# Q and K as two fp32r parts in place of three bf16 parts, in a fused attention and feed-forward layer

## The chip, the cores and the metric

One Trainium2 chip, all 8 NeuronCores. Each core works alone on half of the positions of one of the four sequences (core // 2 is the sequence, core % 2 the parity of the positions). Nothing is exchanged between cores. The time is the device time of the slowest core, in microseconds (us), and a kernel is told by the median of its runs. The engines are named as in the profile: PE multiplies matrices (PEld is its loading of weights), DVE is the vector engine, ACT the scalar engine, POOL is GpSimd, SP issues transfers. ACT issues some transfers too (ACTq). PS is PSUM, eight banks of 128 x 512 fp32.

## The reference

```python
q = rope((x @ Wq.T).reshape(b, s, 32, 16))      # x is (4, 512, 512) fp32
k = rope((x @ Wk.T).reshape(b, s, 8, 16))       # 8 K/V heads, each shared by 4 Q heads
logits = q . k / 4, causal; attn = softmax(logits)
x = layernorm(x + (attn @ v) @ Wo.T)
W_i = mean_w_i + mean(|w_i - mean_w_i|) * sign(w_i - mean_w_i)     # i = 1, 2, 3; 1792 x 512
x = layernorm(x + (silu(x @ W1.T) * (x @ W3.T)) @ W2.T)
```

The softmax is peaked (Wq and Wk are eight times the usual size), so the logits are wanted in nearly full fp32 precision.

## The kernel before

The program is written by hand: each engine has its own list of instructions, with a semaphore wait ahead of what needs one. Nothing is scheduled by a tool; the order of the code in each engine's block is the order of the work.

**Projections and rope.** PE multiplies x with Wk, Wq (two halves) and Wv into four PSUM banks (L652 to L671). DVE applies the rotation to K (r = 0) and to the two halves of Q (r = 1, 2) in `rope_product`, into `ra` (L459 to L478).

**Parts.** PE multiplies bf16 faster than fp32, so each of K and Q is split into three bf16 parts: hi = bf16(v) by ACT (L345), rest = v - hi (POOL, L294, or DVE, L486), mid = bf16(rest) by ACT (L349), lo = rest - mid (POOL L296, DVE L489). The product q.k is the sum of six products of parts. They are stacked along the contraction: `Qs` and `Ks` hold six blocks of 16 rows (one block for each pair in `Q_PARTS`, `K_PARTS`, L38 and L39), 96 rows in all, so that one matmul gives the sum. `send_parts` (L206 to L214) brings the parts to their rows by transfers from SBUF to SBUF: `parts` has 128 partitions of 512 elements (partition = dimension x head), the destination 16 partitions of 8 x 512 elements. A part that is used in several blocks is sent several times. There are six transfers for K, six for each half of Q; K and the first half go out from SP (L237 to L240), the second half from ACT (L347, L353, L354), after K has landed (`k_in`, L344). Then SP goes on with the loads of the weights (L241).

**Attention.** It runs in 11 stages (L557, L765), one for each of 8 groups of 4 heads and three more. In stage st the group g1 = st has its first pass: 6 units of logits (`pass1`, L685), whose largest value in each row DVE finds out of PSUM with a mask added (`maximum`, L503; a custom instruction and a read of its result for each head and half). `negM` then holds minus the maximum, 128 queries x 8. The maxima must come into rows 96 and 97 of `Qs`, under which `Ks` holds ones, so that the second pass subtracts them. So `split_max` (L507) makes two bf16 parts of them (`mp`, by a cast, L513, and a subtraction, L515), PE transposes them in the next stage (`turn_max`, L697), DVE copies them out of PSUM (`copy_max`, L521), and ACT sends them (`send_max`, L384, one transfer of 4 KB, semaphore `max_in`). Two stages after the first pass (LAG = 2) the second pass `pass2` (L717) makes transposed logits, ACT takes the exponential (`exp_unit`, L374), PE multiplies with V (`pv`, L728). `pass2` of a group waits for its `max_in` (L710).

**The weights of the feed-forward part.** 21 chunks (7 for each of w1, w3, w2) come in with their means: `base` (kept) and `ring` (3 slots). POOL subtracts (`diff`, L275), ACT takes signs (`sign_abs`, L334) and absolute values with their sum (L337), for odd chunks up to 13 DVE sums the absolute values (`abs_sum`, L455). A slot is refilled once both are done (`load`, L227 to L232). Which chunk is dealt with in which stage is the table `CHUNKS_AT` (L52), on ACT behind the exponentials, on DVE after unit 3. From chunk 4 on, loads wait for the first `max_in` (L243). When both sums are known DVE makes base + coefficient x sign (`make`, L554), ACT and POOL or DVE split it into two fp32r parts (L413, L289, L584), and PE does three fp32r products (`three`, L819).

Of the kernel before, what the change touches and what calls it, by code (L numbers as in the profile page):

```python
# [18 lines left out]
BF16 = mybir.dt.bfloat16  # L19
ALU = mybir.AluOpType  # L20
# [17 lines left out]
Q_PARTS = (0, 0, 1, 1, 0, 2)  # L38
K_PARTS = (0, 1, 0, 1, 2, 0)  # L39
KROWS = len(Q_PARTS) * HD  # L40
MROWS = KROWS + 2
NC = F // P // 2
# [20 lines left out]
def layer(nc, xt, x, wk, wq, wv, wo, ws, bs, cos, sin, ident, identb, mask1, mask2, out):  # L63
# [10 lines left out]
    filled = sem("filled")  # L74
    projected, roped, hi_out, v_out = (sem(n) for n in ("projected", "roped", "hi_out", "v_out"))
    rest_out, mid_out, lo_out = sem("rest_out"), sem("mid_out"), sem("lo_out")
# [3 lines left out]
    max_split, max_turned, max_copied, max_in = (sem(n) for n in ("max_split", "max_turned", "max_copied", "max_in"))  # L80
# [26 lines left out]
    def new(name, shape, dt):  # L107
        return at(name, shape, dt, take(int(np.prod(shape[1:])) * (2 if dt == BF16 else 4)))

    sg13_at = take(2 * NC * CW * 2)  # L110
    sg13 = at("sg13", [P, 2 * NC, CW], BF16, sg13_at)
# [8 lines left out]
    mp = new("mp", [P, 2, GH * QT], BF16)  # L120
    mT = new("mT", [2 * GH * QT, P], BF16)
# [11 lines left out]
    ra, rb = [at("ra0", [P, S], F32, early + 24576)], [at("rb0", [P, S], F32, early + 26624)]  # L133
    base3 = at("base3", [P, NC, CW], F32, early)
    parts_at = early + 28672
    parts = [at(f"parts{i}", [P, 3, S], BF16, parts_at + i * 4096) for i in range(2)]
    XH, XL = (at(n, [P, KT, Q], F32R, parts_at + i * 4096) for i, n in enumerate(("XH", "XL")))

    qs_at = take(NC * CW * 4)
    Qs = at("Qs", [P, NH, Q], BF16, qs_at)  # L140
    base2 = at("base2", [P, NC, CW], F32, qs_at)
    ks_at = take(NC * CW * 2)
    Ks = at("Ks", [P, NKV, S], BF16, ks_at)
    sg2 = at("sg2", [P, NC, CW], BF16, ks_at)
# [12 lines left out]
    Ot = at("Ot", [P, Q], F32, parts_at + 4096 + 3 * S * 2)  # L157
    ring_at = take(RING * CW * 4)
    ring = at("ring", [P, RING, CW], F32, ring_at)
    ra.append(at("ra1", [P, S], F32, sg13_at + (2 * NC - 2) * CW * 2))  # L160
    rb.append(at("rb1", [P, S], F32, sg13_at + (2 * NC - 1) * CW * 2))

    def base(c):
        return (base1, base3)[c // NC][:, c % NC] if c < 2 * NC else base2[:, (c + W2_FIRST) % NC]

    def signs(c):
        return sg13[:, c] if c < 2 * NC else sg2[:, (c + W2_FIRST) % NC]
# [38 lines left out]
    def send_parts(eng, r, part, made):  # L206

        to = Ks[:] if r == 0 else Qs[:, NH // 2 * (r - 1):NH // 2 * r, :].rearrange("p (n i) q -> p n (i q)", i=2)
        if r == 0 and part == 0:
            eng.wait_ge(filled, 2)  # L210
        eng.wait_ge(made, r + 1)
        for n in range(len(Q_PARTS)):
            if (Q_PARTS if r else K_PARTS)[n] == part:
                eng.dma_start(to[HD * n:HD * (n + 1)], parts[r % 2][:, part]).then_inc(k_in if r == 0 else q_in[r - 1], 16)  # L214

    with nc.Block() as block:  # L216

        @block.sync
        def _(sp):
# [17 lines left out]
            for r in range(2):  # L237
                send_parts(sp, r, 0, hi_out)
                send_parts(sp, r, 1, mid_out)
                send_parts(sp, r, 2, lo_out)  # L240
            for c in range(2, NC):  # L241
                if c == RING + 1:
                    sp.wait_ge(max_in, 16)  # L243
# [4 lines left out]
            sp.wait_ge(q_in[1], 96)  # L248
# [4 lines left out]
            sp.wait_ge(max_in, 16 * NKV)  # L253
# [12 lines left out]
        def _(pool):  # L266
            pool.memset(ones[:], 1.0).then_inc(filled, 1)
            pool.memset(Ks[:], 1.0).then_inc(filled, 1)
            pool.memset(V[:], 1.0).then_inc(filled, 1)
            pool.memset(expo[:], -0.5).then_inc(filled, 1)  # L270
            pool.memset(mk1[:, 0:2 * P], 0.0).then_inc(filled, 1)
            def diff(c):
# [19 lines left out]
            for r in (0, 2):  # L292
                pool.wait_ge(hi_out, r + 1)
                pool.tensor_tensor(rb[0][:], ra[0][:], parts[0][:, 0], ALU.subtract).then_inc(rest_out, 1)  # L294
                pool.wait_ge(mid_out, r + 1)
                pool.tensor_tensor(parts[0][:, 2], rb[0][:], parts[0][:, 1], ALU.subtract).then_inc(lo_out, 1)  # L296
                if r == 0:
                    diff(0)
                    diff(1)

# [4 lines left out]
            for c in range(2, 3 * NC - W2_FIRST):  # L305
                diff(c)
# [18 lines left out]
        def _(act):  # L325
# [15 lines left out]
            for r in range(3):  # L341
                act.wait_ge(roped, r + 1)
                if r == 2:
                    act.wait_ge(k_in, 96)  # L344
# [3 lines left out]
                act.wait_ge(rest_out, r + 1)  # L348
                act.activation(parts[r % 2][:, 1], rb[r % 2][:], ACT.Copy).then_inc(mid_out, 1)  # L349
                if r == 1:  # L350
                    sign_abs(0)
                    sign_abs(1)
            send_parts(act, 2, 1, mid_out)  # L353
            send_parts(act, 2, 2, lo_out)  # L354
# [27 lines left out]
            def send_max(g):  # L382
                act.wait_ge(max_copied, g + 1)
                act.dma_start(Qs[KROWS:MROWS, GH * g:GH * (g + 1), :].rearrange("a h q -> a (h q)"), mT[:]).then_inc(max_in, 16)  # L384

            for st in range(STAGES):
                g2, g3 = st - LAG, st - LAG - 1
                todo = CHUNKS_AT.get(st, ())
                if 0 <= g3 < NKV:
# [53 lines left out]
        def _(dve):  # L443
# [15 lines left out]
            def rope_product(r, i):  # L459
# [6 lines left out]
                if i == 0:  # L466
# [3 lines left out]
                    if r == 2:  # L470
                        dve.wait_ge(lo_out, 1)
# [8 lines left out]
            for i in range(3):  # L480
                rope_product(0, i)
            for i in range(3):
                rope_product(1, i)
            dve.wait_ge(hi_out, 2)
            dve.wait_ge(rest_out, 1)
            dve.tensor_tensor(rb[1][:], ra[1][:], parts[1][:, 0], ALU.subtract).then_inc(rest_out, 1)  # L486
            dve.wait_ge(mid_out, 2)
# [446 lines left out]
```

## Time and profile before

| | us |
|---|---|
| median of 3 runs (209.11 to 211.7) | 210.54 |
| span of the profiled execution, slowest core (core 7) | 206.3 |
| spans of all cores | 198.4 to 206.3 |
| first product of the attention (PE L685) | 38.38 |
| first product of the feed-forward part (PE L821) | 130.88 |
| end of the span | 206.3 |

The span runs from the first to the last instruction of a core; the time of a run is measured around the launch. The profiled execution has no time of its own beside its span. The profile page also gives each engine's busy time (PE 156.2, DVE 148.1, ACT 96.5, POOL 114.9 us), in which waits are not counted, and the share of the DMA engines.

### The profile page before, as it was taken

What the parts mean: (1) busy time and instruction counts of PE and PEld (TensorE: products, weight loads), DVE (VectorE), ACT (ScalarE), POOL (GpSimd) and SP (SyncE); (2) the same over time, 40 slices, a digit from 0 to 9 for tenths busy, and PEclk for the clock granted to TensorE, in tenths of its full rate; (3) what the DMA queues carried; (4) which work ended last, traced back from release to release, by engine and by line L of the source; (5) the groups of instructions that cost most, each with busy time, mean ns of one, the idle gap of its engine ahead of it and who ended that gap; (6) DMA issues with size and microseconds to landing.
All of it is one profiled execution on the core that took longest, in us unless ns stands there. A gap on an engine that the chain in (4) does not pass through costs nothing. (4 is left out here: it accounts for less than half of the span.)

```text
span 206.3 us, 2791 instructions; the slowest of 8 cores (198.4 to 206.3 us)
## 1 busy us (share of the span) xinstructions
PE 156.2 (76%) x1006; PEld 108.5 (53%) x1006; DVE 148.1 (72%) x263; ACT 96.5 (47%) x128; POOL 114.9 (56%) x57
## 2 busy tenths in 40 slices
PE   7299930467978959984996816799996999989980
PEld 7037930112334423442443315699996998856750
DVE  0006772499688988897018959949999999999544
ACT  0201343204659738873858774626366625534200
POOL 8002624344085564444047499539999677987511
PEclk9859885555579997999599995599998899999996
DMA  5999999981998990966498982000000000000002
GB/s 84 217 332 309 159 164 183 291 170 21 323 370 229 257 335 16 366 206 245 160 280 286 308 294 102 3 0 0 3 0 0 0 3 0 0 2 5 0 0 102
DMA packets 12159, 30.05 MB, mean 146 GB/s; under 512 B 1648, under 2 KB 5232, under 8 KB 12016
## 3 DMA queue, kind: packets, MB, share of 16 engines
q1 hardware_dynamic: 10128, 28.05, 47.1%
q10 hardware_dynamic: 2016, 1.80, 3.9%
q8 instruction: 8, 0.13, 0.3%
q14 instruction: 7, 0.06, 0.1%
HBM read 26.94 MB, written 0.52 MB: 133 GB/s over the span
## 5 line engine op out<-in xcount | busy, mean ns | idle before, releaser
L275 POOL TENSOR_TENSOR ring<-ring,base 128x1024 f32<-128x1024 f32 x21 | 53.5, 2549 | 47.8 <-DMA ring<-ws 47.7
L554 DVE SCALAR_TENSOR_TENSOR base<-sg,coef,base 128x1024 f32<-128x1024 bf16 x21 | 43.6, 2085 | 0.1
L289 POOL TENSOR_TENSOR WL<-base,WH 128x1024 fp32r<-128x1024 f32 x12 | 34.2, 2853 | 15.1 <-ACT WH L413 7.7
L503 DVE CUSTOM_DVE_ANT_0 masked<-PS,mk 128x256 bf16<-128x256 f32 (+1 forms) x64 | 33.6, 553 | 10.7 <-PE PS L685 10.1
L821 PE MATMUL PS<-XH,WH 128*128 128x256 f32 x112 | 33.7, 301 | 3.4 <-POOL WL L289 1.8
L822 PE MATMUL PS<-XL,WH 128*128 128x256 f32 x112 | 33.2, 296 | 0.0
L823 PE MATMUL PS<-XH,WL 128*128 128x256 f32 x112 | 33.0, 295 | 0.0
L685 PE MATMUL PS<-Ks,Qs 96*128 96x256 bf16 (+1 forms) x64 | 23.0, 410 | 12.3 <-DMA Qs<-parts 10.7
L334 ACT ACTIVATE sg<-ring 128x1024 bf16<-128x1024 f32 x21 | 22.0, 1050 | 17.7 <-POOL ring L275 11.4
L374 ACT ACTIVATE Pt<-PS 128x768 f32<-128x768 f32 (+1 forms) x24 | 20.5, 880 | 14.7 <-PE PS L718 14.1
L821 PEld LDWEIGHTS PS<-XH,WH 128*128 128x128 f32 x112 | 22.9, 205 | 4.3 <-POOL WL L289 2.3
L413 ACT ACTIVATE WH<-base 128x1024 fp32r<-128x1024 f32 x21 | 21.9, 1050 | 6.5 <-DVE base L554 6.5
L822 PEld LDWEIGHTS PS<-XL,WH 128*128 128x128 f32 x112 | 23.0, 206 | 0.0
L823 PEld LDWEIGHTS PS<-XH,WL 128*128 128x128 f32 x112 | 23.0, 205 | 0.0
L717 PE MATMUL PS<-Qs,Ks 98*128 98x512 bf16 (+2 forms) x48 | 18.0, 415 | 2.3 <-ACT Pt L374 1.4
L584 DVE TENSOR_TENSOR WL<-base,WH 128x1024 fp32r<-128x1024 f32 x9 | 19.4, 2155 | 0.1
L685 PEld LDWEIGHTS PS<-Ks,Qs 96*128 96x128 bf16 x64 | 5.6, 107 | 24.4 <-issue 15.5
L303 POOL TENSOR_TENSOR h_parts<-hf,h_parts 128x512 fp32r<-128x512 f32 x7 | 15.6, 2234 | 0.3 <-ACT h_parts L435 0.3
L435 ACT ACTIVATE h_parts<-hf 128x512 fp32r<-128x512 f32 x7 | 4.4, 634 | 23.5 <-DVE hf L625 23.5
L337 ACT ACTIVATE ring<-ring 128x1024 f32<-128x1024 f32 x14 | 14.8, 1057 | 0.4
L728 PE MATMUL PS<-Pt,V 128*32 128x256 f32 (+3 forms) x256 | 14.4, 335 | 0.0
L472 DVE TENSOR_TENSOR ra<-PS,cs 128x512 f32<-128x512 f32 x3 | 2.1, 688 | 17.0 <-PE PS L656 15.6
(75 smaller groups left out, 243.6 us busy)
## 6 DMA issues: line engine op xcount, KB each, us to landing
base<-bs SPq DMA_DIRECT2D x21, 512.0 KB, 7.2
ring<-ws SPq DMA_DIRECT2D x21, 512.0 KB, 6.4
xT<-xt SPq DMA_DIRECT2D x4, 256.0 KB, 9.7
wqT<-wq SPq DMA_DIRECT2D x2, 512.0 KB, 12.7
woT<-wo SPq DMA_DIRECT2D x1, 1024.0 KB, 7.3
Ks<-parts SPq DMA_DIRECT2D x6, 128.0 KB, 8.4
Qs<-parts SPq DMA_DIRECT2D x6, 128.0 KB, 9.2
Qs<-parts ACTq DMA_DIRECT2D x6, 128.0 KB, 8.1
```

The lines of the kernel that those rows point to most:

```text
L275: pool.tensor_tensor(ring[:, c % RING], ring[:, c % RING], base(c), ALU.subtract).then_inc(diff_out, 1)
L289: pool.tensor_tensor(WL[wslot(c)][:], base(c), WH[wslot(c)][:].bitcast(F32), ALU.subtract).then_inc(w_low, 1)
L334: act.activation(signs(c), ring[:, c % RING], ACT.Sign).then_inc(sign_out, 1)
L374: act.activation(dst, src, ACT.Exp, scale=SCALE).then_inc(exped, 1)
L413: act.activation(WH[wslot(c)][:], base(c), ACT.Copy).then_inc(w_high, 1)
L503: least = dve.tensor_tensor_reduce(masked[:, n % 2, c], PS[:, n % 2, c], mk1[:, S - keys:S], -1.0, -MASKED, ALU.add, ALU.min, negM[:, g % ...
L554: dve.scalar_tensor_tensor(out=base(c), in0=signs(c), scalar=coef[:, c // NC:c // NC + 1], in1=base(c), op0=ALU.mult, op1=ALU.add).then_in ...
L584: dve.tensor_tensor(WL[wslot(c)][:], base(c), WH[wslot(c)][:].bitcast(F32), ALU.subtract).then_inc(w_low, 1)
L685: last = pe.matmul(bank[:, keys * i:keys * (i + 1)], Qs[0:KROWS, GH * g + h0 + i, P * t:P * (t + 1)], Ks[0:KROWS, g, 0:keys], start=True, ...
L821: pe.matmul(to, sH, mH, start=first, stop=False)
L822: pe.matmul(to, sH, mL, start=False, stop=False)
L823: return pe.matmul(to, sL, mH, start=False, stop=last)
```

## The change

Q and K are split into two parts of fp32r, a form of fp32 that PE multiplies: hi = fp32r(v) by ACT, lo = v - hi by DVE (`part_low`), no mid part and nothing on POOL. Three products are stacked: `Q_PARTS` = (0, 0, 1), `K_PARTS` = (0, 1, 0), in rows 0, 16 and 64 (`PART_ROWS`); rows 32 to 63 hold zeros, from 80 on ones, so that the contraction has 80 rows, 82 with the maxima. `Qs`, `Ks` and `parts` have four bytes an element in place of two: 9 transfers of 256 KB whose rows at the source are 2 KB, in place of 18 of 128 KB with 1 KB rows. The zeros are written by DVE and POOL at the start.

The maxima are not split ahead of the transposition. PE transposes `negM` as it is, in fp32, as soon as the last maximum is there (`turn_max` waits for `p1_free`); `copy_max` makes two fp32r parts out of PSUM, a copy and a subtraction, and `send_max` issues two transfers of one row each in place of one of two rows.

The signs are one-byte integers in place of bf16, which makes room in SBUF. The last seven `base` chunks lie elsewhere (three in space of their own, so that they don't overlap `Qs`); the conditions for their loads stay. The sign of chunk 1 moves on ACT from before the last hi part to stage 1.

```diff
-Q_PARTS = (0, 0, 1, 1, 0, 2)
-K_PARTS = (0, 1, 0, 1, 2, 0)
-KROWS = len(Q_PARTS) * HD
+Q_PARTS = (0, 0, 1)
+K_PARTS = (0, 1, 0)
+PART_ROWS = (0, HD, 64)
+KROWS = 64 + HD
...
-    sg13 = at("sg13", [P, 2 * NC, CW], BF16, sg13_at)
+    sg13 = at("sg13", [P, 2 * NC, CW], INT8, sg13_at)
...
-    mT = new("mT", [2 * GH * QT, P], BF16)
+    mT = new("mT", [GH * QT, 2, P], F32R)
...
-        for n in range(len(Q_PARTS)):
+        for n, row in enumerate(PART_ROWS):
             if (Q_PARTS if r else K_PARTS)[n] == part:
-                eng.dma_start(to[HD * n:HD * (n + 1)], parts[r % 2][:, part]).then_inc(k_in if r == 0 else q_in[r - 1], 16)
+                if r == 0 and row == PART_ROWS[-1]:
+                    eng.wait_ge(filled, 2)
+                eng.dma_start(to[row:row + HD].bitcast(F32), parts[r % 2][:, part].bitcast(F32)).then_inc(k_in if r == 0 else q_in[r - 1], 16)
...
-            for r in (0, 2):
-                pool.wait_ge(hi_out, r + 1)
-                pool.tensor_tensor(rb[0][:], ra[0][:], parts[0][:, 0], ALU.subtract).then_inc(rest_out, 1)
-                pool.wait_ge(mid_out, r + 1)
-                pool.tensor_tensor(parts[0][:, 2], rb[0][:], parts[0][:, 1], ALU.subtract).then_inc(lo_out, 1)
...
+                for a in range(2):
+                    act.dma_start(Qs[KROWS + a:KROWS + a + 1, GH * g:GH * (g + 1), :].rearrange("a h q -> a (h q)").bitcast(F32),
+                                  mT[:, a].bitcast(F32)).then_inc(max_in, 16)
...
+            def part_low(r):
+
+                dve.wait_ge(hi_out, r + 1)
+                if r == 2:
+                    dve.wait_ge(k_in, PART_DMAS)
+                dve.tensor_tensor(parts[r % 2][:, 1], ra[r % 2][:], parts[r % 2][:, 0].bitcast(F32), ALU.subtract).then_inc(lo_out, 1)
+
+            dve.memset(Ks[32:64].bitcast(F32), 0.0).then_inc(filled_v, 1)
+            dve.memset(Qs[32:64, NH // 2:NH].bitcast(F32), 0.0).then_inc(filled_v, 1)
+            for r in range(3):
+                for i in range(3):
+                    rope_product(r, i)
+                part_low(r)
...
-                n = link(dve.tensor_copy(mp[:, 0], m))
-                dve.wait_ge(chain, n)
-                dve.tensor_tensor(mp[:, 1], m, mp[:, 0], ALU.subtract).then_inc(max_split, 1)
...
+                n = link(dve.tensor_copy(mT[:, 0], t))
+                dve.wait_ge(chain, n)
+                dve.tensor_tensor(mT[:, 1], t, mT[:, 0].bitcast(F32), ALU.subtract).then_inc(max_copied, 1)
...
-                pe.wait_ge(max_split, g + 1)
+                pe.wait_ge(p1_free, N1 * (g + 1))
                 free_turns(turned_before)
-                pe.transpose(PS[0:2 * GH * QT, BANK_M, 0:P // 2].bitcast(BF16), mp[:].rearrange("p a n -> p (a n)"), idb[:]
-                             ).then_inc(max_turned, 1)
+                pe.transpose(PS[0:GH * QT, BANK_M, 0:P], negM[:, g % 2].rearrange("p h t -> p (h t)"), idf[:]).then_inc(max_turned, 1)
```

How the order of instructions moves. On DVE, at the end of the first stage of the attention, before the change (`mp` are the parts of the maxima, `mT` their transpose):

```order
L503 ISA masked_64,negM_65<-PS,mk1_62 128x512
L503 ISA negM_65 128x1
L513 CAST mp_66<-negM_65 128x8
L515 TENSOR_TENSOR mp_66<-negM_65,mp_66 128x8
L503 ISA masked_64,negM_65<-PS,mk1_62 128x256
```

and a few rows on, in the next stage:

```order
L503 ISA negM_65 128x1
L521 COPY mT_67<-PS 16x128
L503 ISA masked_64,negM_65<-PS,mk1_62 128x256
L503 ISA negM_65 128x1
L503 ISA masked_64,negM_65<-PS,mk1_62 128x256
```

The same two places after the change, in one piece:

```order
L503 ISA masked_64,negM_65<-PS,mk1_62 128x512
L503 ISA negM_65 128x1
L503 ISA masked_64,negM_65<-PS,mk1_62 128x256
L503 ISA negM_65 128x1
L503 ISA masked_64,negM_65<-PS,mk1_62 128x256
L503 ISA negM_65 128x1
L512 CAST mT_66<-PS 8x128
L514 TENSOR_TENSOR mT_66<-PS,mT_66 8x128
L503 ISA masked_64,negM_65<-PS,mk1_62 128x256
```

The two instructions between the stages are gone, and the one copy of the transpose has become two.

On ACT, from the first hi part to the first transfer of maxima, before:

```order
L345 ACTIVATE parts0_86<-ra0_83 128x512
L349 ACTIVATE parts0_86<-rb0_84 128x512
L345 ACTIVATE parts1_87<-ra1_113 128x512
L349 ACTIVATE parts1_87<-rb1_114 128x512
L334 ACTIVATE sg13_49<-ring_112 128x1024
L337 ACTIVATE ring_112,asum_69<-ring_112 128x1024
L334 ACTIVATE sg13_49<-ring_112 128x1024
L345 ACTIVATE parts0_86<-ra0_83 128x512
L214 DMA Qs_90<-parts0_86 16x8x512 x3
L349 ACTIVATE parts0_86<-rb0_84 128x512
L357 ACTIVATE V_96<-PS 128x32x16
L384 DMA Qs_90<-mT_67 2x8x128
```

and after:

```order
L344 ACTIVATE parts0_88<-ra0_82 128x512
L344 ACTIVATE parts1_89<-ra1_118 128x512
L333 ACTIVATE sg13_49<-ring_117 128x1024
L336 ACTIVATE ring_117,asum_68<-ring_117 128x1024
L344 ACTIVATE parts0_88<-ra0_82 128x512
L218 DMA Qs_92<-parts0_88 16x8x512 x3
L352 ACTIVATE V_101<-PS 128x32x16
L333 ACTIVATE sg13_49<-ring_117 128x1024
L380 DMA Qs_92<-mT_66 1x8x128 x2
```

The three mid parts are gone, the second half of Q has three transfers in place of six, the second sign comes after V, and each group's maxima go out in two transfers.

## Rows read from the trace of the kernel before

**Rows 1.** page, 40 equal slices of the span, in tenths

```profile
PEclk9859885555579997999599995599998899999996
DMA  5999999981998990966498982000000000000002
```

**Rows 2.** waits: engine, line, waited for: total us, times, longest

```profile
POOL ring L275 <- DMA ring<-ws: 47.7, 17, 10.2
...
PEld PS L697 <- DVE mp L515: 11.4, 8, 2.3
...
PE PS L685 <- DMA Qs<-parts: 10.7, 1, 10.7
DVE masked L503 <- PE PS L685: 10.1, 10, 5.4
```

**Rows 3.** timeline, 23 to 44 us: start, us, engine, line [idle before]

```profile
23.49 4.04 SPq L214 DMA_DIRECT2D Qs<-parts  x6
...
38.38 1.01 PE L685 MATMUL PS<-Ks,Qs 96*128 96x256 bf16 x4 [10.73 <-DMA Qs<-parts]
...
43.45 1.40 DVE L513 CAST mp<-negM 128x8 bf16<-128x8 f32 x1
```

**Rows 4.** DMA, 12 to 16 us, mostly wq in rows of 1 KB

```profile
DMA packets 1174, 1.17 MB, mean 293 GB/s; under 512 B 249, under 2 KB 1066, under 8 KB 1174
```

**Rows 5.** DMA, 28 to 32 us, mostly parts in rows of 1 KB

```profile
DMA packets 645, 0.65 MB, mean 164 GB/s; under 512 B 72, under 2 KB 623, under 8 KB 645
```

**Rows 6.** groups on DVE: busy us, mean ns of one

```profile
L513 DVE CAST mp<-negM 128x8 bf16<-128x8 f32 x8 | 6.5, 809 | 0.3
...
L521 DVE COPY mT<-PS 16x128 bf16<-16x128 bf16 x8 | 1.7, 209 | 1.1 <-DMA Qs<-mT 0.6 <-PE PS L697 0.4
...
L515 DVE TENSOR_TENSOR mp<-negM,mp 128x8 bf16<-128x8 f32 x8 | 1.3, 168 | 0.3
```

**Rows 7.** timeline, 61 to 76 us, stage 4 and the start of stage 5

```profile
61.08 0.33 SPq L232 DMA_DIRECT2D ring<-ws  x1
...
66.17 0.41 DVE L503 CUSTOM_DVE_ANT_0 masked<-PS,mk 128x256 bf16<-128x256 f32 x1
66.33 2.36 POOL L275 TENSOR_TENSOR ring<-ring,base 128x1024 f32<-128x1024 f32 x1 [2.33 <-DMA ring<-ws]
...
67.53 1.02 ACT L374 ACTIVATE Pt<-PS 128x1024 f32<-128x1024 f32 x1
67.54 0.62 ACTq L384 DMA_DIRECT2D Qs<-mT  x1
...
69.03 1.21 DVE L455 TENSOR_REDUCE asum<-ring 128x1 f32<-128x1024 f32 x1
...
70.86 2.35 POOL L275 TENSOR_TENSOR ring<-ring,base 128x1024 f32<-128x1024 f32 x1 [2.17 <-DMA ring<-ws]
...
71.50 1.74 DVE L513 CAST mp<-negM 128x8 bf16<-128x8 f32 x1
...
73.80 0.41 DVE L503 CUSTOM_DVE_ANT_0 masked<-PS,mk 128x256 bf16<-128x256 f32 x1
...
75.14 0.21 DVE L521 COPY mT<-PS 16x128 bf16<-16x128 bf16 x1 [0.57 <-DMA Qs<-mT]
```

**Rows 8.** weight loads of PE by shape: busy us, mean ns

```profile
L821 PEld LDWEIGHTS PS<-XH,WH 128*128 128x128 f32 x112 | 22.9, 205 | 4.3 <-POOL WL L289 2.3 <-issue 1.6 <-DVE WL L584 0.4
...
L685 PEld LDWEIGHTS PS<-Ks,Qs 96*128 96x128 bf16 x64 | 5.6, 107 | 24.4 <-issue 15.5 <-DVE negM L503 7.5
```

**Rows 9.** timeline of PE, 67 us (bf16), neighbours

```profile
67.06 0.38 PE L717 MATMUL PS<-Qs,Ks 98*128 98x512 bf16 x1
...
67.28 0.22 PE L718 MATMUL PS<-idb,mk 128*128 128x128 bf16 x1
```

**Rows 10.** timeline of PE, 192 us (fp32r), neighbours

```profile
192.31 0.39 PE L821 MATMUL PS<-WH,h_parts 128*128 128x512 f32 x1
192.54 0.39 PE L822 MATMUL PS<-WL,h_parts 128*128 128x512 f32 x1
```

More of the change, by code:

```diff
@@ L73, in layer @@
     wq_in = [sem(f"wq_in{p}") for p in range(2)]
-    filled = sem("filled")
-    projected, roped, hi_out, v_out = (sem(n) for n in ("projected", "roped", "hi_out", "v_out"))
-    rest_out, mid_out, lo_out = sem("rest_out"), sem("mid_out"), sem("lo_out")
+    filled, filled_v = sem("filled"), sem("filled_v")
+    projected, roped, hi_out, lo_out, v_out = (sem(n) for n in ("projected", "roped", "hi_out", "lo_out", "v_out"))
     k_in = sem("k_in")
@@ L79, in layer @@
     p1_done, p1_free = sem("p1_done"), sem("p1_free")
-    max_split, max_turned, max_copied, max_in = (sem(n) for n in ("max_split", "max_turned", "max_copied", "max_in"))
+    max_turned, max_copied, max_in = (sem(n) for n in ("max_turned", "max_copied", "max_in"))
     p2_done, exped, pv_done = sem("p2_done"), sem("exped"), sem("pv_done")
@@ L107, in new @@
     def new(name, shape, dt):
-        return at(name, shape, dt, take(int(np.prod(shape[1:])) * (2 if dt == BF16 else 4)))
-    sg13_at = take(2 * NC * CW * 2)
-    sg13 = at("sg13", [P, 2 * NC, CW], BF16, sg13_at)
+        return at(name, shape, dt, take(int(np.prod(shape[1:])) * {BF16: 2, INT8: 1}.get(dt, 4)))
+    sg13_at = take(2 * NC * CW)
+    sg13 = at("sg13", [P, 2 * NC, CW], INT8, sg13_at)
     b1_at = take(NC * CW * 4)
@@ L133, in layer @@
     ra, rb = [at("ra0", [P, S], F32, early + 24576)], [at("rb0", [P, S], F32, early + 26624)]
+    b2_early = [at(f"b2_early{i}", [P, CW], F32, early + 36864 + i * 4096) for i in range(2)] + [new("b2_early2", [P, CW], F32)]
     base3 = at("base3", [P, NC, CW], F32, early)
     parts_at = early + 28672
-    parts = [at(f"parts{i}", [P, 3, S], BF16, parts_at + i * 4096) for i in range(2)]
+    parts = [at(f"parts{i}", [P, 2, S], F32R, parts_at + i * 4096) for i in range(2)]
     XH, XL = (at(n, [P, KT, Q], F32R, parts_at + i * 4096) for i, n in enumerate(("XH", "XL")))
[L139 to L144, printed above, removed]
+    qs_at = take(NH * Q * 4)
+    Qs = at("Qs", [P, NH, Q], F32R, qs_at)
+    b2_late = [at(f"b2_late{i}", [P, CW], F32, qs_at + i * CW * 4) for i in range(W2_FIRST)]
+    ks_at = take(NKV * S * 4)
+    Ks = at("Ks", [P, NKV, S], F32R, ks_at)
+    sg2 = at("sg2", [P, NC, CW], INT8, ks_at)
     pt_cols = [Q - OWN * t for t in range(TT)]
@@ L303, in low_h @@
                 pool.tensor_tensor(h_parts[i][:, 1], hf[:], h_parts[i][:, 0].bitcast(F32), ALU.subtract).then_inc(h_low, 1)
-            for c in range(2, 3 * NC - W2_FIRST):
+            for c in range(3 * NC - W2_FIRST):
                 diff(c)
@@ L347, in _ @@
                     send_parts(act, r, 0, hi_out)
-                act.wait_ge(rest_out, r + 1)
-                act.activation(parts[r % 2][:, 1], rb[r % 2][:], ACT.Copy).then_inc(mid_out, 1)
                 if r == 1:
                     sign_abs(0)
-                    sign_abs(1)
-            send_parts(act, 2, 1, mid_out)
-            send_parts(act, 2, 2, lo_out)
+            send_parts(act, 2, 1, lo_out)
             act.wait_ge(projected, 4)
@@ L478, in rope_product @@
                     dve.tensor_tensor(ra[r % 2][:], ra[r % 2][:], rb[r % 2][:], ALU.add).then_inc(roped, 1)
[L480 to L487, printed above, removed]
-            dve.wait_ge(lo_out, 1)
-            dve.tensor_tensor(parts[1][:, 2], rb[1][:], parts[1][:, 1], ALU.subtract).then_inc(lo_out, 1)
-            for i in range(3):
-                rope_product(2, i)
+            def part_low(r):
[9 more added lines that the diff above has]
+                part_low(r)
             abs_sum(1)
@@ L499, in maximum @@
                 dve.wait_ge(p1_done, n + 1)
+                if u == 0 and g >= 2:
+                    dve.wait_ge(max_turned, g - 1)
                 keys = 2 * P * (t + 1)
@@ L562, in _ @@
                         maximum(g1, u)
-                    if u == N1 - 1 and g1 < NKV:
-                        split_max(g1)
                     if u == 1 and g3 >= 2 and g3 % 2 == 0:
```

60 lines of the change are left out of this document (29 added, 31 removed).

## The prediction

> **What bounds the kernel now.** I read the page's slices first, then the waits, then the timeline stretch by stretch, and last the groups for single durations. The slices show the DMA engines busy from the start to about 40 us, and again until about 120 us with gaps [rows 1]; so up to the middle of the span a transfer may be late, behind it none can. The feed-forward part starts at 130.88 us (the table) and takes 75 us; DVE and POOL share its work, its instructions stay, and only the type of its signs changes. So the change is worth what it moves the start of that part, and the two stretches to look at are the parts with their transfers (19 to 38 us) and the stages of the attention (38 to 96 us).
>
> The first stretch ends in a wait: PE stands still for 10.7 us until the first half of Q has landed [rows 2], and the attention begins at 38.38 [rows 3]. In the second stretch the waits name DVE: PE waits 11.4 us for the parts of the maxima, eight times, while DVE waits for PE 10.1 us in all, of which 5.4 is the wait for that start [rows 2]. DVE's row of one stage shows why: it starts the maxima at 66.17, and works without a gap to 73.80, where the next stage starts [rows 7]. Inside stands a cast of eight numbers that took 1.74 us. So DVE sets the pace of the stages, with a weight stream close behind it: POOL's subtraction of a chunk at 66.33 had waited 2.33 us for its transfer, ended at 68.69, and DVE wanted that chunk at 69.03 [rows 7].
>
> **The change part by part.**
>
> *Transfers of the parts.* The bytes stay: 18 x 128 KB = 9 x 256 KB = 2.3 MB. SP's queue has the last transfer of the first Q half in at 27.5 us (23.49 + 4.04 [rows 3]) and PE starts 10.9 us later, with the DMA engines full throughout [rows 1]; so issuing it 2 us earlier, with the mid parts gone, brings nothing by itself. What matters is how fast the bytes move. Rows of 1 KB from HBM moved at 293 GB/s [rows 4]; the same size of row between SBUF and SBUF moved at 164 GB/s, 645 packets in 4 us [rows 5], which with 16 engines is 0.099 us a packet. The size of the row is then not what slows them; what differs is that all 16 engines write into 16 partitions. I take the rate as it is, and a gain of 0.8 us for fewer packets. Bounds: if the price is by the packet, K and the first half of Q have 1536 packets before and 768 after, and 768 x 0.099 = 76 us of engine time, over 16 engines 4.8 us, go; if longer rows hold the same partitions longer, 1 us is lost.
>
> The Trainium skill, "DMA: Bandwidth & Descriptors", section "Why small descriptors are slow (HBM only)", says that transfers between SBUFs don't suffer from small pieces; "SBUF — State Buffer", section "Door 1: The DMA port swizzle", says that 16 neighbouring partitions are reached through 4 of 16 ports, some 109 GB/s. By these rules the first term is 0, not -4.8. The trace has 164 GB/s there, which lies above that figure but well under the rate from HBM.
>
> *The instructions that made the parts.* POOL loses four subtractions and DVE two of which one is replaced, ACT three copies. All lie ahead of the full queue and are counted at nothing; if the queue were not full, up to 2 us of it would show, which is less than the 4.8 above. New is that DVE waits for K's landing before the last lo part. Behind it stand the sum of chunk 1 and the first maximum; the first maximum needs the same landing and a later one, so it loses nothing. The zeros are written on idle engines before 15 us.
>
> *Maxima.* DVE loses the cast, 8 x 0.809 = 6.5 us, and the subtraction, 1.3 us; most of the cast is stall, since the subtraction on the same eight numbers takes 0.168 [rows 6]: at 71.50 POOL was in the middle of a subtraction, and the cast ended (73.24) as POOL did (73.21) [rows 7]. DVE gets a subtraction out of PSUM behind the copy; the nearest rows are 0.209 and 0.168 [rows 6], with a link I take 0.22, 1.8 us for eight. Net -6.0 us. Since the new pair reads PSUM as the copy of 0.209 does, which never stalled, I expect no new stall; if both stalled as the cast did, 5 us would come back. All of it is on DVE's row, which has the pace, so I count it whole.
>
> *fp32r in place of bf16 on PE.* A product of 512 columns starts 0.22 us before the next in bf16 [rows 9] and 0.23 us in fp32r [rows 10]: no second pass. A weight load takes 0.107 in bf16 and 0.205 in fp32r [rows 8]. There are 14 loads to a stage (8 in the first pass, 6 in the second). Mostly they hide under the product before, but six now come behind a mask product of 128 or 256 columns (the row at 67.28), which covers less than one of 512. I take +0.15 us a stage, +1.2. Bounds: 0, and all loads laid open, 14 x 8 x 0.098 = 11.0 us.
>
> *Two transfers of maxima.* Issuing one takes ACT 0.62 us, under the first exponential of 1.02 [rows 7]; two take 1.24, 0.22 more than the cover. In six stages that is 1.3 us of ACT, of which I put 0.4 on the path. On the other side stands the wait of 0.57 us at 75.14, for a transfer sent at 67.54 [rows 7]: bounds -0.6 and +1.3.
>
> *Weight stream.* Chunk 7 came 0.34 us before it was wanted (above). Its slot was refilled at 61.08 [rows 7], which goes back over chunk 4 to the first landing of maxima, and that comes only some 1.3 us earlier (the first cast took 1.40 [rows 3]; with its subtraction gone 1.6, less 0.3 for the new second instruction and its link). DVE would be there some 2.7 us earlier, so it waits 2.7 - 1.3 - 0.34 = 1.1 us. Bounds: 0, and all of the saving but 1.3, that is 4.7.
>
> *One-byte signs, other places of base.* No row shows either. They are read and written one element at a time beside an fp32 operand, so 0; bounded by 21 x 0.1 us on both sides, which is 2 us if it all fell on DVE.
>
> Sum: -0.8 - 6.0 + 1.2 + 0.4 + 1.1 = -4.1 us. The span of 206.3 becomes 202.2; the median of the runs, 210.54, stands 4.2 above that span, and 202.2 + 4.2 = 206.4. That is 1.9% faster.
>
> **Rivals.**
>
> *A. The rows were the price.* K and Q land 4.8 us earlier in place of 0.8: -4.1 - 4.0 = -8.1, 202.4. For it: the parts' rows move at little more than half of the rate of wq's. Against: those rows from HBM are as short.
>
> *B. The weight stream holds the pace.* DVE's saving is spent on waits for chunks: POOL waited 47.7 us for transfers in all [rows 2], and the DMA engines are at nine tenths in much of the stretch [rows 1]. Then only the first stall and the start count, -0.8 - 1.3 = -2.1, 208.4. Against: from 76 us on the DMA row has gaps.
>
> *C. PE becomes the bound, and it is slower.* Place: the stages, above all the first three, at half clock, 1.2 GHz (the granted clock stands at 5 tenths there [rows 1]). What PE has in hand is its wait for the parts of the maxima, 11.4 us in eight stages [rows 2], 1.4 each. If the fp32r loads are not hidden, they cost 14 x 0.098 = 1.4 us a stage at full clock and twice that at half: the five later stages keep their length, the three first grow by 1.4, +4.2. The products' 0.01 us more each, 14 in a stage, add 1.1. With the start and the second transfers: -0.8 + 4.2 + 1.1 + 0.4 = +4.9, 215.4; with half of the loads laid open 212. It decides once the loads cost more than the 1.4 us. The Trainium skill, "TensorE: Matmul & The Clock Gate", section "Weight-path perf modes — Fast Weight Load (FWL) and DoubleRow", says that fast loading has no gain for fp32; by that rule the loads double, as the rows show, 0.107 against 0.205.
>
> *D. The transfers of maxima hold the pace.* Sent 1.4 us into a stage and landed up to 7.6 us later (67.54 to 75.1 [rows 7]), they are wanted 0.6 us into the next. If that stays, stages can't be shorter than 8.4 while the queue is full, and those of stages 3 to 5 stay as they are: 3 us of the saving go, -4.1 + 3.0 = -1.1, 209.4. Against: that longest one is above the others.
>
> **How the numbers follow.** My forecast has 0.40, A 0.17, B 0.22, C 0.08, D 0.13. Predicted time 206.4. The range goes from 201.8 (A whole, with half a microsecond under it) to 210.0 (B and D whole, C left out). Two per cent of 210.54 is 4.2 us, so the border is at 206.3, about what a measurement of this kernel can tell from no change. My forecast falls on both sides of it, 0.25 under and 0.15 within, since its losses are guesses and its gain is measured; A is under it (0.17); B and D fall within, but for 0.05; of C 0.06 is over 214.7, the border on the other side. Faster 0.47, same 0.47, slower 0.06.
>
> **What would show it.** Right: PE's first wait for the parts within 1.5 us of 10.7; between the last maximum of a group and the first of the next no more than 0.7 us; the new copy and subtraction near 0.2 us each, at their least and on average alike; the stages from the first to the eighth some 5 us shorter in sum; DVE waiting a microsecond or so for a chunk in stage 4. Wrong: the attention starting by 35 us (A), POOL's subtractions directly ahead of DVE's sums in several stages (B), DVE waiting for the first pass by more than 8 us without the start, with long gaps between weight loads (C), or a wait at the copy of the maxima in several stages (D). A feed-forward part that is not 75 us would mean that the signs cost something.

## The result and the profile after

The changed kernel takes 224.56 us in the median (222.35 to 226.32, 4 runs) where the kernel before takes 210.41 (209.11 to 211.7, 4 runs). The ratio is 1.0685, 95% interval [1.0567, 1.0802]: 14 us slower, and outside the predicted range. In some executions of every kernel one die shows a lower granted clock and the time is some per cent longer: medians and ranges are over all executions, ratios and intervals over the others alone, of which three kernels below have a single one (e4 220.03, e13 206.3, e14 220.72 us). The profiled execution takes 222.35 us, with core 0 the slowest. The feed-forward part lasts 75.4 us there (145.2 to 220.6), as long as before, and starts 14.3 us later; so the whole loss lies ahead of it.

The cores of the kernel after (span, mean granted clock), the longest and the shortest:

```profile
core 0: 220.6 us, clock 0.752
...
core 7: 210.7 us, clock 0.838
```

The longer cores have the lower clocks; before, all cores had 0.835 to 0.882. The page of core 0, busy tenths in 40 slices of 5.5 us, shows where:

```profile
PE   7379800889999999999999862679998899898980
...
PEclk9789965555555555555558999559999699999996
DMA  5999999709996550657319979300000000000002
```

Against [rows 1] the clock stays at 5 tenths, 1.2 GHz, for fifteen slices, while PE's row is full of nines. Windows of 6 us on PE of core 0 (length, busy and count, granted clock, share of the DMA engines, GB/s):

```profile
48.00:54.00 6.00, 5.82 (x20) 0.50 0.65 182
54.00:60.00 6.00, 6.00 (x42) 0.50 1.00 289
60.00:66.00 6.00, 6.00 (x25) 0.50 0.94 309
66.00:72.00 6.00, 6.00 (x42) 0.50 0.63 222
72.00:78.00 6.00, 6.00 (x30) 0.50 0.42 142
78.00:84.00 6.00, 6.00 (x36) 0.50 0.49 178
84.00:90.00 6.00, 6.00 (x44) 0.50 0.00 1
```

PE never waits there and the clock does not rise. On core 7 of the same execution it rose at 77.7 us:

```profile
72.00:78.00 6.00, 6.00 (x26) 0.53 0.59 194
78.00:84.00 6.00, 5.99 (x58) 1.00 0.48 178
84.00:90.00 6.00, 5.80 (x55) 1.00 0.51 176
```

At half the clock a busy PE gets through fewer instructions: 20 to 44 in the windows of core 0 above, 58 and 55 here at full clock. A stage (from the first maximum of a group to that of the next) lasts 10.07 us in the median of the 33 of the stages 3 to 7 that ran wholly at 1.2 GHz, and 5.95 in the three wholly at 2.4 GHz. These are two prices of nearly the same work in one kernel (the stages differ in their work on weight chunks).

What the loads did at either level stands in PE's timeline. Core 0 at half clock, start and length of products:

```profile
69.76 0.63 PE L709 MATMUL PS<-Qs,Ks 82*128 82x512 f32 x1
70.19 0.33 PE L710 MATMUL PS<-idb,mk 128*128 128x128 bf16 x1
70.28 0.77 PE L709 MATMUL PS<-Qs,Ks 82*128 82x512 f32 x1
70.86 0.33 PE L710 MATMUL PS<-idb,mk 128*128 128x128 bf16 x1
70.95 0.78 PE L678 MATMUL PS<-Ks,Qs 80*128 80x512 f32 x1
```

One score product with its mask took 0.52 us and the next 0.67 (70.28 to 70.95). Core 7 at full clock, products (PE) and weight loads (PEld):

```profile
79.94 0.40 PE L709 MATMUL PS<-Qs,Ks 82*128 82x512 f32 x1
...
80.18 0.20 PEld L709 LDWEIGHTS PS<-Qs,Ks 82*128 82x128 f32 x1
80.22 0.47 PE L709 MATMUL PS<-Qs,Ks 82*128 82x512 f32 x1
```

The pair takes 0.28 us there. The groups of the page on core 0 (busy us, mean ns) answer to [rows 6, 8]:

```profile
L678 PE MATMUL PS<-Ks,Qs 80*128 80x256 f32 (+1 forms) x64 | 36.6, 636 | 13.2 <-DMA Qs<-parts 11.7
...
L678 PEld LDWEIGHTS PS<-Ks,Qs 80*128 80x128 f32 x64 | 18.3, 319 | 25.3 <-issue 13.6
```

Loads of this line had a mean of 107 ns before, over both clocks, and 97 ns at full clock (its core 0, 60 to 84 us). In the windows 60 to 100 us of core 0 they took 325 ns, in 79 to 93 us of core 7, at full clock, 192. The waits of core 0 have turned round against [rows 2] (total us, times, longest):

```profile
DVE masked L503 <- PE PS L678: 22.7, 28, 2.3
ACT Pt L369 <- PE PS L710: 20.8, 23, 1.7
...
PE PS L678 <- DMA Qs<-parts: 11.7, 1, 11.7
```

DVE and ACT wait for PE in nearly every stage; DVE waited for PE 10.1 us before. PE's wait for the first half of Q is as it was, and so are the transfers in it. 28 to 32 us of core 0, against [rows 5]:

```profile
DMA packets 273, 0.65 MB, mean 163 GB/s; under 512 B 28, under 2 KB 28, under 8 KB 273
```

Fewer than half as many packets moved the same 0.65 MB: these transfers between SBUFs are paid by the byte, not by the packet. The two small DVE instructions that replaced cast and subtraction, `L512` and `L514`, took 0.27 to 0.28 us in all sixteen cases, with no stall.

Stretches of the span, means over the eight cores in us (the attention's start is the first maximum; the tail goes from the last maximum to the first product of the feed-forward part):

| | start | stages 0 to 2 | stages 3 to 7 | tail | feed-forward starts |
|---|---|---|---|---|---|
| before | 38.0 | 19.1 | 35.0 | 36.1 | 128.2 |
| after | 39.3 | 19.1 | 48.9 | 34.6 | 141.9 |
| change | +1.3 | 0 | +13.9 | -1.5 | +13.7 |

All of it is in stages 3 to 7. That the first three did not change hides two effects: with the new path of the maxima alone (e1 below) they take 16.3 us, so the new products cost 2.8 us there too. The steps of the granted clock, read for every core, fit: counted from the attention's start, the clock first left 1.2 GHz after 15.5 us before (median of the cores, 14.2 to 17.0), and after 70.3 us now (37.5 to 78.8). In what follows this is called the rise. The clock can fall again behind it, so the time spent at 1.2 GHz within stages 3 to 7 is the second measure: 4.7 us in the mean of the cores before, 44.9 after.

### The profile page after: what moved, and what is told of

It is laid out like the page before. It is cut to its first block and busy times, and to the rows that moved or that the text cites. A ratio compares the mean times of both kernels' runs of the same rounds, so it can differ in the third digit from the quotient of the medians.

```text
span 220.6 us, 2776 instructions; the slowest of 8 cores (210.7 to 220.6 us)
## 1 busy us (share of the span) xinstructions
PE 180.5 (82%) x1006; PEld 127.0 (58%) x1006; DVE 152.0 (69%) x258; ACT 95.4 (43%) x125; POOL 113.2 (51%) x54
## 5 line engine op out<-in xcount | busy, mean ns | idle before, releaser
L283 POOL TENSOR_TENSOR ring<-ring,base 128x1024 f32<-128x1024 f32 x14 | 33.0, 2359 | 62.8 <-DMA ring<-ws 62.8
L503 DVE CUSTOM_DVE_ANT_0 masked<-PS,mk 128x256 bf16<-128x256 f32 (+1 forms) x64 | 33.9, 552 | 22.7 <-PE PS L678 22.7
L678 PE MATMUL PS<-Ks,Qs 80*128 80x256 f32 (+1 forms) x64 | 36.6, 636 | 13.2 <-DMA Qs<-parts 11.7
L678 PEld LDWEIGHTS PS<-Ks,Qs 80*128 80x128 f32 x64 | 18.3, 319 | 25.3 <-issue 13.6
L547 DVE SCALAR_TENSOR_TENSOR base<-sg,coef,base 128x1024 f32<-128x1024 int8 x14 | 30.4, 2180 | 0.0
L333 ACT ACTIVATE sg<-ring 128x1024 int8<-128x1024 f32 x21 | 21.9, 1049 | 15.1 <-issue 8.7
L709 PE MATMUL PS<-Qs,Ks 82*128 82x512 f32 (+2 forms) x48 | 27.0, 620 | 0.3 <-ACT Pt L369 0.3
L297 POOL TENSOR_TENSOR WL<-base,WH 128x1024 fp32r<-128x1024 f32 x8 | 22.1, 2764 | 8.9 <-ACT WH L412 7.6
L710 PE MATMUL PS<-idb,mk 128*128 128x128 bf16 (+1 forms) x48 | 16.8, 351 | 0.0
L709 PEld LDWEIGHTS PS<-Qs,Ks 82*128 82x128 f32 x48 | 15.4, 322 | 0.9 <-ACT Pt L369 0.7
L283 POOL TENSOR_TENSOR ring<-ring,b_early 128x1024 f32<-128x1024 f32 x3 | 7.1, 2358 | 17.2 <-DMA ring<-ws 17.2
L412 ACT ACTIVATE WH<-base 128x1024 fp32r<-128x1024 f32 x14 | 14.6, 1047 | 1.6 <-DVE base L547 1.6
```

The source lines that it names most:

```text
L283: pool.tensor_tensor(ring[:, c % RING], ring[:, c % RING], base(c), ALU.subtract).then_inc(diff_out, 1)
L297: pool.tensor_tensor(WL[wslot(c)][:], base(c), WH[wslot(c)][:].bitcast(F32), ALU.subtract).then_inc(w_low, 1)
L333: act.activation(signs(c), ring[:, c % RING], ACT.Sign).then_inc(sign_out, 1)
L503: least = dve.tensor_tensor_reduce(masked[:, n % 2, c], PS[:, n % 2, c], mk1[:, S - keys:S], -1.0, -MASKED, ALU.add, ALU.min, negM[:, g % ...
L547: dve.scalar_tensor_tensor(out=base(c), in0=signs(c), scalar=coef[:, c // NC:c // NC + 1], in1=base(c), op0=ALU.mult, op1=ALU.add).then_in ...
L678: last = pe.matmul(bank[:, keys * i:keys * (i + 1)], Qs[0:KROWS, GH * g + h0 + i, P * t:P * (t + 1)], Ks[0:KROWS, g, 0:keys], start=True, ...
```

## The experiments

Two theories stood at first. **Clock:** the stages run at 1.2 GHz for 55 us more, and something in the new products keeps them there. **Loads:** the fp32r loads are not hidden, and that alone is the price. Rivals were the new path of the maxima, the layout, the signs. Each time stands beside that of the kernel before in the same comparison.

| kernel | us | before | ratio [95%] | rise, us (range) |
|---|---|---|---|---|
| e1 new maxima alone | 208.26 | 209.37 | 1.0083 [1.0025, 1.0140] | 13.8 (12.5-18.2) |
| e2 signs alone | 210.51 | 209.37 | 1.0186 [1.0098, 1.0274] | 15.6 (14.4-17.3) |
| e3 bf16 | 203.32 | 209.37 | 0.9888 [0.9677, 1.0098] | 28.2 (14.9-38.0) |
| e4 warm start | 222.54 | 209.37 | - | 77.9 (37.6-78.3) |
| e5 bf16, 2 loads | 204.93 | 210.13 | 0.9717 [0.9611, 0.9824] | 26.6 (16.9-44.3) |
| e6 masks paired | 219.35 | 210.13 | 1.0349 [1.0199, 1.0499] | 41.8 (26.2-63.4) |
| e7 128 rows | 211.56 | 210.13 | 1.0145 [1.0099, 1.0191] | 12.9 (12.4-16.3) |
| e8 bf16, 128 rows | 202.72 | 210.13 | 0.9596 [0.9455, 0.9736] | 12.8 (11.7-14.2) |
| e9 96 rows | 214.34 | 208.60 | 1.0274 [1.0113, 1.0435] | 27.6 (16.7-42.4) |
| e10 128 rows, paired | 212.06 | 208.60 | 1.0189 [1.0079, 1.0300] | 13.4 (12.4-16.2) |
| e11 e1, chunks later | 209.52 | 208.60 | 1.0049 [0.9992, 1.0106] | 13.7 (12.7-15.8) |
| e12 128 rows in pass 1 | 212.47 | 208.60 | 1.0204 [1.0106, 1.0303] | 19.3 (17.2-20.0) |
| e13 bf16, 3 loads | 211.23 | 207.75 | - | 32.4 (26.3-62.2) |
| e14 128 rows, 2 loads | 231.48 | 207.75 | - | 33.3 (20.1-45.7) |

A dash: the comparison gave no ratio, and the medians stand alone. A ratio can differ from that of the two medians by some tenths of a per cent, in e1, e2 and e3 by more than one.

**e3, bf16 operands in the new layout.** It leaves out the precision of fp32r: Q and K have two bf16 parts.

```
-    Qs = at("Qs", [P, NH, Q], F32R, qs_at)
+    Qs = at("Qs", [P, NH, Q], BF16, qs_at)
...
```

The same for Ks, parts and mT.

> The changed kernel with bf16 in Q, K, their parts and the maxima, the layout of 80 rows, the three products, the nine transfers (now of 1 KB rows, half of the bytes) and the maxima's path unchanged; it leaves out the precision that fp32r keeps. If fp32r on PE (loads laid open, and what follows from them) is the loss, the time falls below that of before: some 4 us from the maxima and 2 to 4 us from half the bytes, 201 to 206 us, with the clock rising near 55 us. If the loss lies in the layout, the split or the path of the maxima, it stays above 215.

The type alone takes some 20 us off the changed kernel. Its attention starts at 32.4 us in the mean, 6.9 earlier than after, since half the bytes move; its stages 3 to 7 take 38.5 in place of 48.9. So layout, split and maxima are cleared, and the four-byte type is the cause: by its bytes at the start, and by fp32r in the products behind it, where stages 0 to 7 take 55.6 us in place of 68.0.

**e4, PE kept at work ahead of the start.**

```
+            keep_clock(14)
             pe.wait_ge(k_in, PART_DMAS)
+            keep_clock(10)
```

> The changed kernel with 24 idle products on PE (14 ahead of the wait for K, 10 behind it), where PE stood still for 12 us, so that the attention begins at full clock. If the granted clock is most of the loss, the stages run at 2.4 GHz and 8 us or more come back, 211 to 216. If the loads alone are the loss, or if the clock falls again at once in the first stages, it stays at 221 to 226, with the clock of the stages at 0.5.

Windows of e4, core 3, whose attention starts at 35.8 us:

```profile
35.20:38.60 3.40, 2.15 (x7) 1.00 1.06 216
38.70:113.70 75.00, 74.07 (x376) 0.50 0.55 187
```

The clock is at 2.4 GHz as the attention starts, falls 3 us later and stays down for 75 us, as in the change. So it went on four cores; on core 4 it rose again after 37.6 us, and on cores 0, 2 and 5 the idle products had not brought it up by the start. The time stays within the 221 to 226 of the second case. How the attention starts is not what matters.

**e5, e13: loads doubled and tripled in bf16.** A product of 8 columns with the same weights goes ahead of each score product (in e13 two), and is overwritten by the real one:

```
+                    pe.matmul(bank[:, keys * i:keys * i + 8], Qs[0:KROWS, GH * g + h0 + i, P * t:P * (t + 1)],
+                              Ks[0:KROWS, g, 0:8], start=True, stop=True)
                     last = pe.matmul(bank[:, keys * i:keys * (i + 1)], ...
```

> The bf16 form of the changed kernel (e3, 203.3 us) with a second weight load of the same operand ahead of each of the 14 score products of a stage, through a product of 8 columns that the real one overwrites; Q and K are held to 16 bits as in e3. Loads then take twice 0.107 us, as one of fp32r does at full clock. If laid-open loads are what stretched the stages and kept the clock down, half-clock stages come near 10 us, the clock rises late, and the time is 214 to 224. If it is something else in fp32r, the time stays at 203 to 208.

> e5 with two extra weight loads ahead of each score product in place of one (bf16, 80 rows, Q and K to 16 bits): three loads of 0.107 us come to the 0.32 us that one of fp32r took at half clock. If load time keeps the clock down, half-clock stages are near 10 us, the clock rises 40 us or more behind the attention's start and the time is 208 to 218. If the loads only stretch the stages, it rises at 20 to 35 us as in e3 and e5, and the time is 205 to 208.

e5 ends at 204.93 us with the rise of e3 (26.6 against 28.2): on the side of "something else in fp32r", and against the loads. Both texts set a bf16 load at 0.107 us; at half clock it took more. The groups of loads of e13, core 7, 60 to 90 us:

```profile
L678 PEld LDWEIGHTS PS<-Ks,Qs 80*128 80x128 bf16 x48 | 5.3, 132 | 6.3 <-DVE negM L502 4.2 <-issue 1.1
...
L680 PEld LDWEIGHTS PS<-Ks,Qs 80*128 80x128 bf16 x24 | 2.5, 105 | 0.0
```

Three loads are 2 x 132 + 105 = 369 ns, over the 325 of one in fp32r. A half-clock stage is 9.87 us there in the median, close to the 10.07 of the change; e5's is 9.49. So e13 carries the change's load time. Its rise is 32.4 us in the median and not 70, and its range overlaps with those of e3 and e5. In the execution that was traced, one of 211.23 us, five of its cores spent 35 us or more of the later stages at 1.2 GHz (28.4 in the mean of all, e3 16.3), since the clock fell again on two of them; but the 206.3 us of its quickest execution and the rise are what the text expects if loads only stretch the stages. So e5 and e13 don't show that load time keeps the clock down, and they show that it is not all that does. The added products of 8 columns are work of PE too, and no run parts them from their loads.

**e14, loads doubled in fp32r at 128 rows** (e7 with the edit of e5).

> e7 (fp32r, 128 rows, 211.6) with a second load of the same operand ahead of each score product, through a product of 8 columns that the real one overwrites. If load time keeps the clock down, it rises 25 us or more behind the attention's start and the time is 218 to 228; if it only stretches the stages, the rise stays within 20 us and the stages at full clock go from 5.9 to 7 or 8, 213 to 222.

The rise goes from 12.9 to 33.3 us, with ranges that don't meet, and a later stage wholly at full clock from 6.44 to 7.20 in the median. So both things that the text holds against each other happened, and in fp32r at 128 rows a second load, with its short product, makes the rise late.

**e7, e9, e12: rows of the contraction.** e7 takes all 128 rows in both passes, e9 takes 96, e12 takes 128 in the first pass alone. The rows added to Q hold zeros, those of K ones, so the sums don't change.

```
+            pool.memset(Qs[64:P].bitcast(F32), 0.0).then_inc(filled, 1)
...
-                    last = pe.matmul(..., Qs[0:KROWS, ...], Ks[0:KROWS, g, 0:keys], start=True, stop=True)
+                    last = pe.matmul(..., Qs[:, ...], Ks[:, g, 0:keys], start=True, stop=True)
```

> The changed kernel with contractions over all 128 rows in both passes (rows 82 to 127 of Q are zeros, of K ones), in place of 80 and 82. If the granted clock hangs on the rows at work, it rises earlier and the time falls to 208 to 216. If it hangs on the loads, the stages stay at 10.1 us at half clock and the time at 222 to 226.

> The changed kernel with contractions over 96 rows in both passes (zeros in Q's rows 82 to 95), between the 80 and 82 of the change (the clock rose 38 to 79 us behind the attention's start, 224 us) and the 128 of e7 (12 to 17 us, 211.6). If the time at half clock goes with the rows at work, this lands between: a rise 20 to 50 us behind the start, 213 to 221. If only the last rows decide, it is one of the two ends.

> e7 with 128 rows in the first pass alone; the second keeps 82. The first pass has 3072 of the 5632 columns of a stage's score products. If the rows of both count, it rises some microseconds later than in e7 and the time is 212 to 218; if the first pass alone does it, 211.6; if it is the second pass that counts, 218 to 224.

The granted clock of the slowest core: e7, then e9, then e12.

```profile
PEclk9999985555879769999699995579999699999997
```

```profile
PEclk9789975555795559975999965579999699999996
```

```profile
PEclk9769965555559979985999996799998799999996
```

Nothing but rows of zeros in Q brings 13 us back by the medians, some 11 by the ratios (1.0685 and 1.0145), and the four kernels stand in order: 80 rows rise after 70.3 us, 96 after 27.6, 128 in one pass after 19.3, 128 in both after 12.9. Some neighbours' ranges overlap, those of 80 and 128 rows don't; the time at 1.2 GHz in stages 3 to 7 has the same order, 44.9, 17.0, 6.9 and 3.4 us. A weight load is not shorter with more rows (324 to 343 ns at half clock in e14), so this is a cause apart from load time. In windows of e7, core 2, the rise looks like this:

```profile
48.00:54.00 6.00, 5.64 (x18) 0.51 0.38 105
54.00:60.00 6.00, 4.10 (x46) 1.00 0.90 287
```

**e8, bf16 and 128 rows.**

> The bf16 form (e3) with contractions over all 128 rows. In e3 the clock rose 16 to 38 us behind the start of the attention, in e1 (96 rows) 11 to 18. If rows matter, it rises within 18 us here and the time falls by 1 to 3 us below e3's 203.3; if not, no change.

The rise moves from 28.2 to 12.8 us, and the time hardly (202.72 against 203.32): the time at 1.2 GHz in stages 3 to 7 falls from 16.3 to 6.4 us, but those stages shorten by 0.6 us only (38.5 to 37.9), as the weight stream is waited for in its place (stage 3 still takes 9.8 us in the mean, 9.7 in e3). Rows matter in bf16 too; they are worth little where another wait takes over.

**e6 and e10, masks behind both score products of a unit.**

```
-                        last = pe.matmul(to[:, :, 0:OWN], mk2[:], ...)
+                        masks.append((to, heads))
+                for to, heads in masks:
+                    last = pe.matmul(to[:, :, 0:OWN], mk2[:], ...)
```

> The changed kernel with the mask products of a unit behind both of its score products, in place of one behind each: three of the six loads of fp32r that came behind a short mask product now come behind a score product. By the loads' theory a half-clock stage goes from 10.1 to 9.6 or 9.7, and if the clock hangs on it, it rises earlier: 214 to 220 against 224. If mask products had nothing to do with it, no change.

> e7 (128 rows, 211.6) with the mask products behind both score products of a unit (e6). The loads then laid open cost little: where the clock is up, e7's stages were 5.9 us as DVE sets them, so only the two or three stages at half clock shorten by 0.3 us each: 210 to 211.5. If the loads cost much at full clock as well, 207 to 209.

At 80 rows a half-clock stage shortens to 9.78 us, 0.3 less, and the rise comes 28 us sooner, with ranges that overlap: 5 us gained by three hidden loads a stage. That leans to load time as a part of the cause at 80 rows. At 128 rows the same edit is worth nothing.

**e1 and e11, the maxima alone.** e1 is the kernel before with the new path of the maxima, two bf16 parts made as they leave PSUM. e11 moves ACT's and DVE's share of two chunks a stage later.

```
-CHUNKS_AT = {1: (2,), 2: (3, 4), 3: (5, 6), 4: (7,), ...
+CHUNKS_AT = {1: (2,), 2: (3,), 3: (4, 5), 4: (6, 7), ...
```

> The kernel before with the change's path of the maxima alone (transposed in fp32, split into two bf16 parts as they leave PSUM, two transfers); Q, K and signs stay bf16. My forecast's terms -6.0 (cast and subtraction off DVE), +0.4 (second transfer) and +1.1 (weight stream) make 206 us. The theory that the loss of the whole change lies on TensorE (fp32r loads, granted clock) expects 204 to 208 too. The rival that the new path itself costs (an fp32 transposition on PE, two issues on ACT, a later landing) expects 211 to 216.

> e1 (208.3) with ACT's and DVE's work on two weight chunks a stage later (2: 3; 3: 4 and 5; 4: 6 and 7). In e1 ACT stood 4.6 us waiting for chunk 4 with the transfers of maxima and an exponential behind it, and stage 3 took 10.2 us against 7.5 before. If that wait ate the saving of the maxima, stage 3 shortens to 8 and the time is 205 to 207. If the stream merely comes as late and is waited for one stage on, no change or 1 us slower, 208 to 209.5.

e1 gains nothing that shows: 208.26 us lies between the two ranges of its text, and the ratio is above 1. Its first three stages take 16.3 us in the mean in place of 19.1, and stage 3 takes 10.2 in place of 7.5. Core 4, timeline around that stage:

```profile
54.76 2.34 POOL L274 TENSOR_TENSOR ring<-ring,base 128x1024 f32<-128x1024 f32 x1 [7.83 <-DMA ring<-ws]
...
57.13 1.06 ACT L333 ACTIVATE sg<-ring 128x1024 bf16<-128x1024 f32 x1 [4.63 <-POOL ring L274]
58.23 1.29 ACTq L384 DMA_DIRECT2D Qs<-mT  x2
...
60.61 0.61 PE L709 MATMUL PS<-Qs,Ks 98*128 98x512 bf16 x1 [4.36 <-ACT Pt L373]
```

POOL waits for a chunk, ACT for POOL, and behind ACT's work on the chunk stand the transfers of maxima and the exponential that PE waits for. In e11 stage 3 takes 8.5 us and stage 4 9.2 in place of 6.5: the stream comes when it comes, and is waited for one stage on.

**e2, one-byte signs alone.**

> The kernel before with one-byte signs alone. All theories but one expect 210.4 +- 1; if int8 beside fp32 costs DVE and ACT something, each of the 21 sums on DVE takes 0.1 us more and the time is up to 212.5.

210.51 against 209.37 in the medians, within the 210.4 +- 1 of the text; but the ratio is 1.0186 with an interval clear of 1, which would be near 4 us. In the profiled execution the mean of the cores shows no loss (feed-forward starts at 125.9 us, 128.2 before). The multiply-add of DVE that reads the signs, e2:

```profile
L555 DVE SCALAR_TENSOR_TENSOR base<-sg,coef,base 128x1024 f32<-128x1024 int8 x21 | 42.9, 2052 | 0.1
```

42.9 us for 21, against 43.6 before. So reading one byte costs DVE nothing and gives next to nothing. Where the loss of the ratio would come from was not looked for; that the signs cost the whole change something is not excluded.

## Why the prediction was wrong

- *Transfers of the parts, -0.8.* Wrong in sign, small. The start came 1.3 us later in the mean (+1.3 against bounds of -4.8 to +1). The reason given for no large gain held: the price is not by the packet (273 packets in place of 645 for the same 0.65 MB), and e3 with half the bytes started 6.9 us earlier. That agrees with the Trainium skill, "DMA: Bandwidth & Descriptors", section "Why small descriptors are slow (HBM only)". Rival A falls with it. Why the start came later was not found.
- *Maxima on DVE, -6.0.* Mis-sized, and out of place. Two instructions of 0.278 us stand in for 0.809, 0.168 and 0.209, which is (1.186 - 0.556) x 8 = 5.0 us. In the change DVE no longer had the pace, so it could not show; alone, in e1, it was given back at the weight stream. That is the mechanism of rival B, which had a smaller chance than my forecast. That its 208.4 lies beside e1's 208.26 is luck: it holds 0.8 for transfers that e1 doesn't change, and e1 stands against 209.37.
- *fp32r on PE, +1.2, bounds 0 and 11.0.* **This step failed.** Loads were priced near full clock, 0.098 us more each, and the granted clock itself was carried over from the trace of before without a word. At half clock a load takes 325 ns. PE then had the pace in the stages at 1.2 GHz, and there were eight of these on six of the cores, in place of three. The upper bound laid all loads open and still left the clock as it was, so it did not bound: stages 3 to 7 grew by 13.9 us. e7 parts this. With the clock up, the same fp32r loads leave those stages at 36.2 us (35.0 before); the 12.7 us from 48.9 to 36.2 are what the clock made of it. e7 shows too that the clock is not the whole miss: its ratio is 1.0145, some 3 us slower, where the forecast was 4.1 faster. Its attention starts at 39.6 us, and the saving on DVE does not show in stages 3 to 7.
- *Second transfer, +0.4; signs, 0.* Too small to be told apart here. In the change the copy of the maxima waited for a transfer once, 0.6 us, so rival D did not come about.
- *Weight stream, +1.1.* In the change PE was later than the stream, and the term did not show. In e1, where it could, it was mis-sized: stages 0 to 7 take 54.1 us there (16.3 + 37.8) and took 54.1 before, so the stream and what stands behind it took back the whole 5.0.
- *Rival C* named the place and the side, "PE becomes the bound", and gave 215.4 with a chance of 0.08. Its line "the five later stages keep their length" is where it missed: they were the ones that grew. The first part of its test did hold, DVE waiting for the first pass by more than 8 us without the start: 22.7. Its own mechanism, loads not hidden, is real but smaller: by e3's nearly whole half-clock stages of 8.6 to 8.9 us on cores 4 to 6 it is 1.2 to 1.5 us of the 10.07, against the 2.8 that twice 1.4 gives. By the Trainium skill, "TensorE: Matmul & The Clock Gate", section "Weight-path perf modes — Fast Weight Load (FWL) and DoubleRow", which it cited, there is no fast loading in fp32; the traces agree at full clock, with 97 ns in bf16 and 192 in fp32r.

The clock itself was the thing to predict. The trace of before had shown PE at 1.2 GHz in the first three stages and the rise behind them; that a PE with more to do might not rise was no term of the sum.

## What stays open

e13 has the load time of the change in bf16 and rises twice as early. What in fp32r at 80 rows keeps the clock down beside the few rows was not separated: more load time delays the rise at 128 rows in fp32r (e14), and did not show that it does in bf16 (e5, e13). Why rows of zeros bring the clock up is not shown by any run. All rises are of one profiled execution of each kernel on eight cores, and the ranges are wide.

## The best version found

e8 takes 202.72 us against 210.13, ratio 0.9596 [0.9455, 0.9736]. All its four executions (202.36 to 203.97) lie below all thirteen of the kernel before (205.26 to 215.96), but the nearest two by 1.3 us only: that it is faster is firmer than by how much. It holds Q, K and the maxima to two bf16 parts, so it computes less precisely than either kernel. Of the kernels that keep the precision none is shown to beat the kernel before.

## What to carry to other kernels

The granted clock is part of a TensorE estimate: work out a stage at 1.2 GHz and at 2.4 GHz, and ask what changes in the products next to the point where the trace shows the rise. fp32r weights in a contraction of 80 rows cost twice here, by their loads and by a clock that came later; rows of zeros cost no time that shows and brought most of it back. And a saving on the engine that has the pace is worth only what the next stream behind it lets through.

## What was not expected of the hardware

- PE that was busy without a gap stayed at 1.2 GHz from 54 to 118 us (core 0), while PE that was busy for 4.0 to 5.5 us of each 6 kept 2.4 GHz in the kernel before (its core 0, 60 to 84 us).
- Rows of zeros (in Q, against ones in K) in a contraction moved the rise from 70.3 us to 12.9 behind the start in fp32r, and from 28.2 to 12.8 in bf16.
- A weight load of bf16 took 97 ns at full clock and 105 to 150 at half, one of fp32r 192 ns at full clock and 325 to 343 at half.
